# Two-image attention stage of a vision tower: second norm moved by one step, roots before copies, one copy split

## The diff under test

VectorE's second norm of a unit moves from the end of step n-1 into step n, behind the first statistics and the centring of the next unit (a helper `second_norm`; it adds four instructions to no step, they only move). GpSimd computes both roots first, then makes both pixel copies one after the other; the root of the second norm is now that of unit n-4. ScalarE's pixel copy of four columns becomes two of two columns (a helper `pixels`), one ahead of `probsT`, one behind `xn2T`; `xn2T` is now behind `probsT`; the exponentials are issued in two halves with `hT` between them (a helper `exps`), each half waiting for its own maxima. TensorE's embedding matmul 3 goes ahead of the turn of `xn2`. Waits on `pix_ready` count two per unit.

```diff
@@ TensorE
                 if 0 in js:
-                    wait(pe, pix_ready, n + 1)
+                    wait(pe, pix_ready, 2 * n + 1)
                     wait(pe, hT_ready, n)
+                if 2 in js:
+                    wait(pe, pix_ready, 2 * n + 2)
...
+                patch(n, k, [3])
                 if live(n, 4, UNITS):
                     u = n - 4
                     wait(pe, h2_step, (u + 1) * H2_STEPS)
                     for t in range(TPU):
                         last = turn(p_tr[:, t * TILE:(t + 1) * TILE], xn2[:, (k - 4) % 2, t, :])
                     last.then_inc(xn2_turned, 1)
-                patch(n, k, [3])
@@ ScalarE
+            def pixels(n, k, first, end):
+                if not live(n, 0, UNITS):
+                    return
+                if first == 0:
+                    image_there(act, n, k)
+                act.copy(pix[:, k % 2, first:end, :], by_column(k, slice(first, end))).then_inc(pix_ready, 1)
+
+            def exps(n, k, m):
+                if not live(n, 2, UNITS):
+                    return
+                u = n - 2
+                wait(act, max_ready, 2 * u + m + 1)
...
+                for i in range(2):
+                    c = slice(0, TILE) if i == 0 else slice(TILE, CAUSAL)
+                    act.activation(probs[:, (k - 2) % 2, m, c], p_score[m][:, c], ACT.Exp,
...
                     act.mul(uT[:, (k - 2) % 2, :], p_mm[:, 0:COLS], score_scale[:, 0:1]).then_inc(uT_ready, 1)
-                if live(ahead, 0, UNITS):
-                    image_there(act, ahead, k_ahead)
-                    js = slice(0, half // 2)
-                    act.copy(pix[:, k_ahead % 2, js, :], by_column(k_ahead, js)).then_inc(pix_ready, 1)
-                if live(n, 4, UNITS):
-                    u = n - 4
-                    wait(act, xn2_turned, u + 1)
-                    act.copy(xn2T[:, (k - 4) % 2, :], p_tr[:, 0:COLS]).then_inc(xn2T_ready, 1)
+                pixels(ahead, k_ahead, 0, 2)
                 if live(n, 3, UNITS):
                     u = n - 3
                     wait(act, probs_turned, u + 1)
                     for m in range(2):
                         act.copy(probsT[:, (k - 3) % 2, m, :], p_ptr[m][:, 0:CAUSAL]).then_inc(probsT_ready, 1)
+                if live(n, 4, UNITS):
+                    u = n - 4
+                    wait(act, xn2_turned, u + 1)
+                    act.copy(xn2T[:, (k - 4) % 2, :], p_tr[:, 0:COLS]).then_inc(xn2T_ready, 1)
+                pixels(ahead, k_ahead, 2, 4)
+                if live(n, 3, UNITS):
+                    u = n - 3
                     wait(act, mixed, u + 1)
                     act.copy(mixT[:, (k - 3) % 2, :], p_mm[:, 0:COLS]).then_inc(mixT_ready, 1)
-                if live(n, 2, UNITS):
...
+                exps(n, k, 0)
                 if live(n, 0, UNITS):
...
                     act.activation(hT[:, k % 2, :], p_embed[:, 0:COLS], ACT.Identity,
                                    bias=bias[:, 0:1]).then_inc(hT_ready, 1)
+                exps(n, k, 1)
@@ VectorE
+            def second_norm(n, k):
+                if not live(n, 4, UNITS):
+                    return
+                u = n - 4
+                s = (k - 4) % 2
+                wait(dve, rstd2_ready, 2 * (u + 1))
...
+                for t in range(TPU):
+                    dve.tensor_scalar(xn2[:, s, t, :], h2[:, s, t, :], mv2[:, s, t, 0:1],
+                                      rstd2[:, s, t:t + 1], ALU.subtract, ALU.mult).then_inc(h2_step, 1)
...
-                    st.then(dve.tensor_tensor(cent[:], hcur[:, r], bcast(mv[:, s, :, 0], D), ALU.subtract))
+                    st.mark(dve.tensor_tensor(cent[:], hcur[:, r], bcast(mv[:, s, :, 0], D), ALU.subtract))
+                    second_norm(n, k)
+                    wait(dve, ln_step, st.base + st.k)
                     st.then(dve.tensor_reduce(amax[:], cent[:], X, ALU.max, apply_absolute_value=True))
...
-                    wait(dve, rstd2_ready, 2 * (u + 1))
...
-                    for t in range(TPU):
-                        st.mark(dve.tensor_scalar(xn2[:, s, t, :], h2[:, s, t, :], mv2[:, s, t, 0:1],
-                                                  rstd2[:, s, t:t + 1], ALU.subtract, ALU.mult))
@@ GpSimd
-                for part, (skew, step, at, m, v, r, ready, per) in enumerate((
-                        (1, ln_step, 8, mv, vare, rstd, rstd_ready, LN_STEPS),
-                        (3, h2_step, 13, mv2, vare2, rstd2, rstd2_ready, H2_STEPS))):
+                for skew, step, at, m, v, r, ready, per in (
+                        (4, h2_step, 13, mv2, vare2, rstd2, rstd2_ready, H2_STEPS),
+                        (1, ln_step, 8, mv, vare, rstd, rstd_ready, LN_STEPS)):
...
-                    if live(ahead, 0, UNITS):
-                        if part == 0:
-                            image_there(pool, ahead, k_ahead)
+                if live(ahead, 0, UNITS):
+                    image_there(pool, ahead, k_ahead)
+                    for part in range(2):
                         js = slice(half // 2 + 2 * part, half // 2 + 2 * part + 2)
                         pool.tensor_copy(pix[:, k_ahead % 2, js, :], by_column(k_ahead, js)).then_inc(pix_ready_pool, 1)
```

More of the change, by code:

```diff
@@ L382, in emit @@
                 if live(n, 0, UNITS) and not (isinstance(n, int) and n == 0):
-                    wait(sp, pix_ready, n - 1, apart=True)
+                    wait(sp, pix_ready, 2 * (n - 1), apart=True)
                     wait(sp, pix_ready_pool, 2 * (n - 1))
@@ L522, in emit_act @@
         def emit_act(act):
+            def pixels(n, k, first, end):
[9 more added lines that the diff above has]
+                wait(act, max_ready, 2 * u + m + 1)
+                if m == 0 and u >= 4:
+                    wait(act, h2_step, (u - 3) * H2_STEPS)
+                for i in range(2):
+                    c = slice(0, TILE) if i == 0 else slice(TILE, CAUSAL)
+                    act.activation(probs[:, (k - 2) % 2, m, c], p_score[m][:, c], ACT.Exp,
+                                   bias=negmax[:, (k - 2) % 2, m, i:i + 1],
+                                   accum_out=rowsum[:, (k - 2) % 4, 2 * m + i:2 * m + i + 1]).then_inc(exp_ready, 1)
             def emit(ahead, k_ahead):
@@ L533, in emit @@
                     act.copy(xdT[:, (k - 2) % 2, :], p_tr[:, 0:COLS]).then_inc(xdT_ready, 1)
+                if live(n, 2, UNITS):
+                    u = n - 2
                     wait(act, u_ready, u + 1)
                     act.mul(uT[:, (k - 2) % 2, :], p_mm[:, 0:COLS], score_scale[:, 0:1]).then_inc(uT_ready, 1)
-                if live(ahead, 0, UNITS):
-                    image_there(act, ahead, k_ahead)
-                    js = slice(0, half // 2)
-                    act.copy(pix[:, k_ahead % 2, js, :], by_column(k_ahead, js)).then_inc(pix_ready, 1)
-                if live(n, 4, UNITS):
-                    u = n - 4
-                    wait(act, xn2_turned, u + 1)
-                    act.copy(xn2T[:, (k - 4) % 2, :], p_tr[:, 0:COLS]).then_inc(xn2T_ready, 1)
+                pixels(ahead, k_ahead, 0, 2)
                 if live(n, 3, UNITS):
@@ L579, in emit_dve @@
         def emit_dve(dve):
+            def second_norm(n, k):
[4 more added lines that the diff above has]
+                wait(dve, rstd2_ready, 2 * (u + 1))
+                if u >= 2:
+                    wait(dve, xn2_stored[s], (u // 2) * 16)
+                    wait(dve, xn2_turned, u - 1)
+                for t in range(TPU):
+                    dve.tensor_scalar(xn2[:, s, t, :], h2[:, s, t, :], mv2[:, s, t, 0:1],
+                                      rstd2[:, s, t:t + 1], ALU.subtract, ALU.mult).then_inc(h2_step, 1)
             def emit(n, k):
@@ L607, in emit @@
                     assert st.k == LN_STEPS, st.k
+                else:
+                    second_norm(n, k)
                 if live(n, 2, UNITS):
@@ L635, in emit @@
                     dve.wait_ge(h2_step, st.base + st.k)
-                    wait(dve, rstd2_ready, 2 * (u + 1))
-                    if not isinstance(u, int) or u >= 2:
-                        wait(dve, xn2_stored[s], (u // 2) * 16 if isinstance(u, int) else (u - s) * 8)
-                        wait(dve, xn2_turned, u - 1)
-                    for t in range(TPU):
-                        st.mark(dve.tensor_scalar(xn2[:, s, t, :], h2[:, s, t, :], mv2[:, s, t, 0:1],
-                                                  rstd2[:, s, t:t + 1], ALU.subtract, ALU.mult))
-                    assert st.k == H2_STEPS, st.k
+                    assert st.k == H2_STEPS - TPU, st.k
             straight(dve, emit, DEPTH, UNITS)
```

## The program it belongs to

```python
h = tok_ref(x, w, b, 16)                      # 64 images, 3x224x224, patches of 16
h = h + attn_ref(layernorm(h), Wq, Wk, Wv)
xn = layernorm(h); logits = xn @ Wr           # head of the first expert layer
...
def attn_ref(x, Wq, Wk, Wv):
    q, k, v = bitlinear(x, Wq), bitlinear(x, Wk), bitlinear(x, Wv)   # x quantised by token, w to -1, 0, 1
    scores = einsum('bqd,bkd->bqk', q, k) * B ** -0.5
    return einsum('bqk,bkd->bqd', softmax(where(causal, scores, -inf)), v)
```

## Where the time went without the edit

| | |
|---|---|
| time, median of 3 runs (lowest to highest) | 2119.74 us (2119.27 to 2124.66) |
| profiled execution: its own time, its span | 2122.72 us, 2121.0 us |
| busy over the span: PE, DVE, ACT, POOL | 82%, 61%, 50%, 53% |
| the stage of the change | from the start to about 490 us of the span |
| VectorE's second norm (L641) | 128 instructions, 66.6 us busy, 49.4 us idle before |
| GpSimd's pixel copies (L664) | 64 instructions, 1507 ns each |
| ScalarE's pixel copy (L539) | 32 instructions, 2889 ns each |

### Its profile

The page is one execution under the profiler, slowest core; times in us unless marked ns, Lnnn a source line. Parts: engine busy times, 40 slices in busy tenths (PEclk is TensorE's granted clock), DMA queues, the critical chain, the costliest instruction groups (busy, mean ns, idle before and its releaser), DMA issues. The chain is left out here.

```text
span 2121.0 us, 45135 instructions
## 1 busy us (share of the span) xinstructions
PE 1746.9 (82%) x13349; PEld 1248.0 (59%) x13350; DVE 1287.9 (61%) x4881; ACT 1051.6 (50%) x2435; POOL 1134.3 (53%) x1035
## 2 busy tenths in 40 slices
PE   4898888884215878289999999999998499998996
PEld 2555555553213655146666666666665489898985
DVE  2788888884654100279999999999987322222322
ACT  2556555552002544156566566566563255555553
POOL 2344434432103887324566566566556477777876
PEclk9999999996556988689999999999999699999998
DMA  8788888841001443311111111111111477776775
GB/s 206 181 194 191 199 199 193 193 116 40 0 23 48 75 64 50 74 29 40 44 44 51 44 44 50 45 44 50 41 40 41 105 130 134 131 133 121 137 130 80
DMA packets 271696, 199.10 MB, mean 94 GB/s; under 512 B 26122, under 2 KB 251948, under 8 KB 271532
## 3 DMA queue, kind: packets, MB, share of 16 engines
q1 hardware_dynamic: 221547, 161.65, 30.3%
q0 software_dynamic: 49984, 35.38, 12.3%
HBM read 144.12 MB, written 52.80 MB: 93 GB/s over the span
## 5 line engine op out<-in xcount | busy, mean ns | idle before, releaser
L2227 POOL DMA_INDIRECT out_dram<-r_yw,r_idx x212 | 328.3, 1549 | 118.3 <-issue 62.9
L2099 POOL DMA_INDIRECT rows_scratch<-routed_row,slot_u x256 | 250.9, 980 | 188.1 <-DVE slot_u L2043 124.7
L1772 ACT ACTIVATE a_probsT<-a_p_sc 98x392 f32<-98x392 f32 x384 | 178.7, 503 | 167.6 <-PE a_p_sc L1556 92.4
L2295 ACT ACTIVATE r_hT<-r_p_up,r_b1T 128x256 f32<-128x256 f32 x424 | 192.1, 473 | 113.4 <-PE r_p_up L2269 107.2
L2256 PEld LDWEIGHTS r_p_y<-w_all,r_hT 128*128 128x128 f32 x1696 | 223.6, 192 | 11.1
L2256 PE MATMUL r_p_y<-w_all,r_hT 128*128 x1696 | 224.2, 276 | 0.0
L2269 PE MATMUL r_p_up<-r_xgT,r_w1e 128*128 128x256 f32 x848 | 221.6, 385 | 0.6 <-ACT r_xgT L2300 0.6
L413 PE MATMUL p_embed<-pix,w_pix 96*128 96x392 f32 x512 | 209.7, 517 | 4.8 <-ACT pix L539 4.8
L656 POOL TENSOR_SCALAR vare<-mv 98x4 f32<-98x4 f32 x64 | 30.4, 476 | 283.9 <-DVE mv L634 208.4
L2312 DVE TENSOR_TENSOR r_yb<-r_p_y,b_all 128x256 f32<-128x256 f32 x106 | 45.0, 425 | 193.9 <-PE r_p_y L2256 185.1
L1868 DVE TENSOR_REDUCE a_negmax<-a_p_max 98x2 bf16<-98x392 f32 x256 | 132.3, 558 | 41.1 <-PE a_p_max L1522 41.0
(11 more groups left out here) (357 smaller groups left out, 4105.7 us busy)
## 6 DMA issues: line engine op xcount, KB each, us to landing
img<-in_x_dram SPq DMA_DIRECT2D x192, 196.0 KB, 4.2
img<-in_x_dram SPq DMA_DIRECT2D x192, 189.0 KB, 4.4
r_w1e<-in_L_ffn_W_dram SPq DMA_DIRECT2D x106, 256.0 KB
r_xg<-rows_scratch SPq DMA_DIRECT2D x106, 130.0 KB
xn_scratch<-xn SPq DMA_DIRECT2D x32, 196.0 KB
h_scratch<-h SPq DMA_DIRECT2D x32, 196.0 KB
h<-h_scratch SPq DMA_DIRECT2D x32, 196.0 KB
h3b<-h_scratch SPq DMA_DIRECT2D x32, 196.0 KB
```

Source lines behind the costliest of these rows:

```text
L1772: act.activation(probsT[:, u % 2, i, :], p_sc[i % 2][:, 0:2 * PAIR], ACT.Exp).then_inc(exped, 1)
L2099: pool.indirect_dma_start(rows_dram, bass.IndirectOffsetOnAxis(ap=slot_u[:, u % ROWS, c, t:t + 1], axis=0), row[:, u % ROWS, c, t, :], Non ...
L2227: pool.indirect_dma_start(acc_dram, bass.IndirectOffsetOnAxis(ap=idx[:, (k - 3) % 4, t:t + 1], axis=0), yw[:, (k - 3) % 4, t, :], None, co ...
L2295: act.activation(hT[:, (k - 1) % 2, f, :], p_up[f][:, 0:G], ACT.Silu, bias=b1T[:, bass.ds(e * FC + f, 1)]).then_inc(act_h, 1)
```

## On the chip

Change in run time: -1.6%.

The changed kernel takes 2086.2 us (median of 8 runs, 2081.43 to 2089.7) against 2119.79 us (8 runs): a ratio of 0.9836, 95% interval 0.9822 to 0.9849, or 33.6 us less. The profiled execution took 2086.19 us, with a span of 2084.4 us. The stage's last logits copy on ScalarE starts at 485.29 us of the span instead of 518.01, so the stage ran to there before the change, not to about 490 us. That is 32.7 us earlier, of the 36.6 us between the two spans: nearly all of the gain arises in this stage.

The account below looks back on a forecast made before the run. VectorE bounds the 14.25 us step; without 2.12 us of root waits it needs 12.1 to 12.6 us, so TensorE limits at 13.0 us. About 27 steps at 1.2 us less give 33 us: 2087 us, range 2073 to 2105 us.

Parts of the forecast that it names:

- VectorE sets the step, through the roots: Steady part: VectorE sets the 14.25 us step; its two waits for GpSimd's roots, 2.12 us, should go, leaving 12.1 us.
- The next limit is TensorE: Steady step after the change: TensorE, busy 12.7 us a step, limits next; with the waits that remain, 13.0 us.
- TensorE's wait for `hT` falls with `hT`'s earlier place: TensorE in the steady step: part of its waiting, for `hT`, falls as `hT` comes earlier; the rest stays; no separate size.
- DMA doesn't bind: Transfers in the steady step: 196 GB/s over 14.25 us, at 244 GB/s reached elsewhere, needs 11.4 us, so no limit.
- VectorE held up to 0.4 us more by copies in a row: VectorE beside GpSimd's back-to-back pixel copies, together 3.0 us: up to 0.4 us added, making 12.1 to 12.6 us a step.
- First units gain nothing: Start of the stage: the first three or so units wait for images and gain nothing, leaving about 27 steady steps.
- The slower side: Copies stall VectorE's quantisation, second pixel half delays `mixT` and TensorE: step 0.3 us longer, 2128 us; chance of slower 0.06.

## Afterwards

### Why the prediction was right

The forecast was 2087 us, by 1.2 us a step over 27 steps; 2086.2 us was measured. The main cause is the one it named. Before the change VectorE set the step, and its two waits for GpSimd's roots, 1.53 and 0.59 us of 14.25, stood on the path that sets the end; giving VectorE other work while the roots are computed took both away, and the mean step fell from 14.22 to 13.05 us. That it fell to just the 13.0 us of the forecast is in part luck: the sum put those 13.0 us down to TensorE alone.

- **VectorE sets the step, through the roots: shown.** With the new order on ScalarE and TensorE alone, both of VectorE's waits stayed at 1.53 and 0.59 us, the step at 14.24 us, and the kernel took 2115.5 us. With GpSimd's new order alone they stayed too, at 2120.7 us. Only the kernels in which the second norm moves have shorter steady steps. But the move alone was worth little, 2113.9 us: the copy behind the second root then delayed the centring (1.45 instead of 0.69 us) and so `xn2`, and TensorE stood 1.42 us a step for it. With GpSimd's order as well, 2103.5 us.
- **The next limit is TensorE: right in kind, near in size.** I had 12.7 us of work and 13.0 us with what waits remain. The steps of 12.57 us, which recur all through the changed kernel and hold throughout once images come in time, have TensorE busy for 98% of the time, or 12.35 us; so the 12.7 us was too much by some 0.35 us; why TensorE reads busier in the slower kernel no run shows.
- **TensorE's wait for `hT` falls with `hT`'s earlier place: the wait fell, but not by that.** Before, TensorE waited 0.88 us in front of the turn of `hT`. With the new order on ScalarE and TensorE alone it still waited 0.88 us; with VectorE's and GpSimd's part alone, `hT` in its old place, the wait was gone. I didn't see that the parts need each other: without the new order on ScalarE and TensorE the step stops at 13.30 us, at waits for `xn2` (0.66 us, 0.22 with that order) and, in front of its weight loads, for `probsT`; and with that order alone nothing falls.
- **DMA doesn't bind: this step failed.** I compared transfer rates (196 GB/s would be 11.4 us a step at 244 GB/s) and left out when the loads are given out. They follow, in one queue, a store that waits for the second norm. In the shorter step the pixel copies waited for images, 9.7 us on ScalarE and 7.2 us on GpSimd in ten steps, against 0.6 us and nothing in as long a stretch before. With the stores given out a unit later these waits went, the step was 12.58 us, and the kernel took 2072.0 us. So of the 13.0 us that I put down to TensorE, 12.57 us is TensorE's and 0.47 us is lateness of images; the sum came out right with a wrong term.
- **VectorE held up to 0.4 us more by copies in a row: hardly any of it came.** Before, the second norm and the product with `rstd` were held 2.3 us (2.24 and 1.38 against 1.12 and 0.16, as they ran in the last steps, which have no copies). After, the product and the instruction behind it are held: they take 1.37 and 1.42 us in one step of the changed kernel, where the same two take 0.16 and 0.17 us unheld, so 2.5 us, and 1.08 and 1.43 us, so 2.2 us, with images in time. VectorE's own step is 11.9 us then, 12.57 less its wait of 0.68 us for `hcur`.
- **First units gain nothing: wrong, and made up for.** From the first unit's `hT` to the fifth's the changed kernel is 6.0 us quicker (53.1 against 59.1 us); the 27 steps behind give 31.5 us; the run-out from the last `hT` to the last logits is 4.5 us longer (49.4 against 44.9 us), which I left out; with a start 0.3 us later that makes 32.7 us, by one profiled execution of each kernel.
- **The slower side, two copies stalling VectorE and ScalarE's second pixel half delaying `mixT`: didn't happen.** Something of the second part is there in steps with late images: in one, the mixing ends at 314.58 us, ScalarE is still at the second half and starts `mixT` at 314.89 us, and TensorE waits 0.17 us for it. With images in time ScalarE waits 0.62 us for the mixing instead, so the half fits in front.

The long run of an instruction that waited for a root is the copy's doing. The kernel before, in its last steps, where no pixels are left to copy, has the same two instructions, the same waits, and short runs:

```profile
475.76 1.12 DVE L641 TENSOR_SCALAR xn<-h,mv,rstd 98x128 f32<-98x128 f32 x4 [1.53 <-issue]
...
480.10 0.16 DVE L595 TENSOR_TENSOR amax<-amax,rstd 98x4 f32<-98x4 f32 x1 [0.59 <-POOL rstd L658]
```

The Trainium skill, "SBUF — State Buffer", section "SBUF: two separate sides", says of the pair of ports that VectorE and GpSimd share that it "is an exclusive lock, not a bandwidth split", held for the whole instruction, and that on VectorE's side it concerns operations in a two-port mode or, against a GpSimd instruction that reads SBUF, with two inputs in SBUF. The traces agree: the product with two inputs takes 1.38 us beside a copy of 1.50 us and 0.16 us without one, while with the second norm moved and GpSimd as before the aggregation of the statistics, with one input, took its 0.38 us with the same kind of copy beside it. The norm and the scaling of four columns, with one tensor as input, were held too; whether they ran in a two-port mode no row shows.

What stays open: how the 0.72 us that the order on ScalarE and TensorE gives divides among the split copy, the earlier `hT` and the moved matmul; these weren't tried apart.

### What to carry to other kernels

Where one engine sets the step and its waits are for a short chain on another, put independent work of the next unit into the gap, and look at what the other engine starts right behind the chain, for that may hold up the very instruction that fills the gap. Sum the next limits before believing the gap's full size: here 2.12 us of waits went and 1.17 us came out, because TensorE at 12.57 us and late images took over. And when a step gets shorter, check not only the rate of the transfers but where in their queue they are given out: moving a store that waits out of the loads' way gave another 12 us by the ratios to the kernel before (0.9781 against 0.9836), 14 us by the medians.

### What the runs showed of the hardware

While GpSimd's pixel copy runs, VectorE's instructions differ: the aggregation of the statistics (`BATCH_NORM_AGGREGATE`, 0.38 us for four) kept its length beside a copy, as did the statistics (`BATCH_NORM_STATS2`, 0.87 us for four) where the last of the four met the copy's first 0.15 us; the centring with two inputs went from 0.69 to 1.45 us, and a scaling of four columns from 0.17 to 1.42 us. Two copies in a row let one VectorE instruction through between them: in the changed kernel two copies run from 323.64 to 326.61 us, the product ends at 325.19 us, half-way, and the next instruction at 326.64 us, with the second copy. So to place copies beside the statistics and their aggregation rather than beside the arithmetic may cost less; that wasn't tried.
